# Attention and a routed expert layer on one core: the last two batches get their own row scratch and tile table, and their tail is dealt out between expert tiles

## The diff under test

- The rows of batches 14 and 15 go to a scratch of their own (`routed_b`), with a table of their own: 119 tiles for the first 14 batches and 23 for the last two, 142 in all where there were 136.
- The two rounds after the last batch are gone. The table of the first 119 tiles is worked out during batch 15, and SyncE issues the first 8 row loads at the end of the first block. What is left of batches 14 and 15 is called by `attention(j)` after (on TensorE before) tile j of the expert stage; one row scatter of GpSimd every fourth tile from 12 to 72.
- The first 88 tiles are written out instead of 8; SyncE's loads all are.
- The token's row is added whole and the weights are doubled, with four times the epsilon in the last layernorm, so GpSimd's halving of 128x128 is gone; it copies the weight column (128x1) that VectorE copied before.
- There is one buffer for the transposed rows in PSUM instead of two, and the row buffers are free for reuse only when the tile's output is made.

```diff
 P_RING = 8
+LATE = 2
 CAP = B * T + P
-TILES = 2 * B * T // P + E
+CAP_B = LATE * T + P
+TILES_A = 2 * (B - LATE) * T // P + E - 1
+TILES_B = 2 * LATE * T // P + E - 1
+TILES = TILES_A + TILES_B
 ROW = D + 2
 TOP_STEPS = 16
 SLOT_STEPS = 5
 V_COLS = R + 1
 
+RING = 8
+UNROLL = 88
...
-    routed_d = nc.dram_tensor("routed_d", (E * CAP + P, ROW), fp32, kind="Internal").ap()
+    routed_a = nc.dram_tensor("routed_a", (E * CAP + P, ROW), fp32, kind="Internal").ap()
+    routed_b = nc.dram_tensor("routed_b", (E * CAP_B + P, ROW), fp32, kind="Internal").ap()
...
                 elif k == 13:
                     dve.wait_ge(S["second_sb"], n.count(1, 1))
-                    step = nc.vector.tensor_scalar(weight_sum[:, :], second[:, :], 1.0, None, ALU.add)
+                    step = nc.vector.tensor_scalar(weight_sum[:, :], second[:, :], 0.5, 0.5, ALU.mult, ALU.add)
...
+            TABLE_STEPS = 14
+
+            def tile_table(dve, done, k, first, tiles, cap, base):
+
+                if k > 0:
+                    dve.wait_ge(done, k)
+                past_t, jump_t, table_t = past[:, 0:tiles, :], past_jump[:, 0:tiles, :], table_f[:, :, 0:tiles]
+                if k == 0:
+                    step = nc.vector.tensor_copy(next_row_i[:, :], next_row[0:1, :])
+                elif k == 1:
+                    step = nc.vector.tensor_tensor(count_e[:, :], next_row[0:1, :], base, ALU.subtract)
+                elif k == 2:
+                    step = nc.vector.tensor_scalar(tiles_i[:, 0, :], count_e[:, :], float(P - 1), None, ALU.add)
+                elif k == 3:
+                    step = nc.vector.tensor_scalar(tiles_i[:, 1, :], tiles_i[:, 0, :], P.bit_length() - 1, None, ALU.arith_shift_right)
...
+                    step = nc.vector.tensor_scalar(tile_row[:, first:first + tiles], table_t[:, 2, :], float(E * cap), None, ALU.min)
+                elif k == 14:
+                    step = nc.vector.tensor_copy(next_row[:, :], base_b[:, :])
+                step.then_inc(done, 1)
+
+            def store_pads(sp, routed, cap, rows):
+                for e in range(E):
+                    end = sp.value_load(next_row_i[0:1, e:e + 1], min_val=e * cap, max_val=e * cap + rows)
+                    sp.dma_start(routed[bass.ds(end, P), :], pad_rows[:, :]).then_inc(pads_stored, 16)
+
+            def load_tile(sp, t, used):
+                row = sp.value_load(tile_row[0:1, t:t + 1], min_val=0, max_val=E * (CAP if t < TILES_A else CAP_B))
+                if used:
+                    wait(sp, used, t - 7)
+                sp.dma_start(x_rows_sb[t % RING][:, :], (routed_a if t < TILES_A else routed_b)[bass.ds(row, P), :]).then_inc(rows_loaded[t % RING], 16)
+
             def schedule(engine, body):
 
                 def flags(n):
                     return 0 <= n < B, 0 <= n + 1 < B, n + 2 < B, 0 <= n - 1 < B, 0 <= n - 2 < B
-                for n in range(-2, B + 2):
+                for n in range(-2, B):
                     body(Batch(0, n), *flags(n))
 
             def maximum_at(b, s):
...
+                            if b.c == B - 1 and 14 <= s <= 14 + TABLE_STEPS:
+                                tile_table(dve, table_a, s - 14, 0, TILES_A, CAP, row_base[:, :])
...
                         spread = prev2 and cur and proj
                         if prev2 and cur and not proj:
-                            scatter(p2, 4, 8)
+                            for k in range(4, 8):
+                                pool.wait_ge(S["st_done"], b.count(STEPS, 14 + 2 * k))
+                                scatter(pool, p2, k, k + 1)
...
-                            scatter(p2, 2, 8)
+                            scatter(pool, p2, 2, 8)
 
                     schedule(pool, body)
+                    residual(pool, Batch(0, B - 1))
+                    places(pool, Batch(0, B - 2))
...
-                    sp.wait_ge(table_step, 1)
-                    for e in range(E):
-                        end = sp.value_load(next_row_i[0:1, e:e + 1], min_val=e * CAP, max_val=e * CAP + B * T)
-                        sp.dma_start(routed_d[bass.ds(end, P), :], pad_rows[:, :]).then_inc(pads_stored, 16)
-                    sp.wait_ge(pads_stored, 16 + 16 * E)
+                    sp.wait_ge(table_a, 1)
+                    store_pads(sp, routed_a, CAP, (B - LATE) * T)
+                    sp.wait_ge(pads_stored, 32 + 16 * E)
                     for n in range(2):
-                        sp.wait_ge(scattered[n], B // 2 * 8 * 16)
+                        sp.wait_ge(scattered[n], (B // 2 - 1) * 8 * 16)
+                    sp.wait_ge(table_a, TABLE_STEPS)
+                    for t in range(RING):
+                        load_tile(sp, t, None)
...
-                    step(0, u)
-                with engine.Fori(1, TILES // RING - 1) as i:
+                for t in range(UNROLL):
+                    step(*divmod(t, RING))
+                with engine.Fori(UNROLL // RING, TILES // RING) as i:
                     for u in range(RING):
                         step(i, u)
-                for u in range(RING):
-                    step(TILES // RING - 1, u)
+                for u in range(TILES % RING):
+                    step(TILES // RING, u)
+
+            def tile_index(i, u):
+
+                return i * RING + u if isinstance(i, int) else -1
+
+            def scattered_all(u):
+
+                return 16 * (TILES // RING + (u < TILES % RING))
...
                 def _(sp):
-                    def load(i, u):
-                        row = sp.value_load(tile_row[0:1, bass.ds(i * RING + u, 1)], min_val=0, max_val=E * CAP)
-
-                        wait(sp, M["half_done"], i * RING + (u - 7))
-                        sp.dma_start(x_rows_sb[u][:, :], routed_d[bass.ds(row, P), :]).then_inc(rows_loaded[u], 16)
-                    loop_tiles(sp, load)
+                    for t in range(RING, TILES):
+                        if t == 64:
+                            sp.wait_ge(table_b, 1)
+                            store_pads(sp, routed_b, CAP_B, LATE * T)
+                        if t == TILES_A:
+                            sp.wait_ge(table_b, TABLE_STEPS)
+                            sp.wait_ge(pads_stored, 32 + 2 * 16 * E)
+                            for n in range(2):
+                                sp.wait_ge(scattered[n], B // 2 * 8 * 16)
+                        load_tile(sp, t, M["y_done"])
...
                 def _(pe):
+                    def attention(j):
+
+                        if j == 0:
+                            pe.wait_ge(S["yn_sb"], n15.count(HG, 3))
+                            y_transpose(pe, n15, 3)
+                        elif j == 2:
+                            pe.wait_ge(S["yn_sb"], n15.count(HG, 4))
+                            y_to_rows(pe, n15)
+                        elif j == 4:
+                            pe.wait_ge(S["ynt_sb"], n15.count(1, 1))
+                            project_out(pe, n15)
+                        elif j == 7:
+                            pe.wait_ge(S["res_ready"], n15.count(1, 1))
+                            pe.wait_ge(S["top_step"], n14.count(TOP_STEPS, 13))
+                            rank(pe, n14)
+                        elif j == 13:
+                            pe.wait_ge(S["slot_step"], n14.count(SLOT_STEPS, 2))
+                            pe.wait_ge(S["x1_ready"], n15.count(QT, QT))
+                            x1_to_rows(pe, n15)
+                        elif j == 15:
+                            pe.wait_ge(S["x1t_sb"], n15.count(1, 1))
+                            gate(pe, n15)
+                        elif j == 24:
+                            pe.wait_ge(S["logits_sb"], n15.count(1, 1))
+                            pe.wait_ge(S["top_step"], n15.count(TOP_STEPS, 13))
+                            rank(pe, n15)
+
                     def x_transpose(i, u):
 
                         pe.wait_ge(rows_loaded[u], i * 16 + 16)
-                        nc.tensor.transpose(xt_ps[u % 2][:, :], x_rows_sb[u][:, 0:D], ident[:, :]).then_inc(M["xt_done"], 1)
+                        nc.tensor.transpose(xt_ps[:, :], x_rows_sb[u][:, 0:D], ident[:, :]).then_inc(M["xt_done"], 1)
 
                     def up(i, u):
                         pi, pu = before_last(i, u)
                         ni, nu = (i, u + 1) if u < RING - 1 else (i + 1, 0)
                         has_last = not (isinstance(i, int) and i == 0 and u < 2)
-                        has_next = not (isinstance(i, int) and i == TILES // RING - 1 and u == RING - 1)
+                        has_next = tile_index(i, u) != TILES - 1
+                        attention(tile_index(i, u))
                         if has_next:
+                            pe.wait_ge(M["xt_out"], i * RING + (u + 1))
                             x_transpose(ni, nu)
                         up(i, u)
                         if has_last:
...
 
                     x_transpose(0, 0)
                     loop_tiles(pe, step)
```

(117 more changed lines are left out.)

## The program it belongs to

```python
x = L0_attn_x                                  # (16, 512, 128) fp32
# attention: 16 heads, q and k heads mapped through V to rank 8, softmax, back through U and Wo
att = softmax(einsum('bhqr,bhkr->bhqk', q @ V, k @ V) / sqrt(8.0))
y = einsum('bhqk,bhkr->bhqr', att, v @ V) @ U.T
x = layernorm(x + y.transpose(0, 2, 1, 3).reshape(B, T, D) @ Wo.T + bo)
# expert layer: 8 experts, the best 2 for each token
topk_scores, topk_idx = top_k(softmax(x @ gate_w.T), 2)
topk_scores = topk_scores / sum(topk_scores, axis=-1, keepdims=True)
h = relu(einsum('td,ehd->teh', x, w1) + b1)    # HID = 512
expert_out = einsum('teh,edh->ted', h, w2) + b2
x = layernorm(x + einsum('ted,te->td', expert_out, combine))
```

## Baseline

| what | value |
|---|---|
| median of 3 runs (lowest to highest) | 1183.03 us (1179.2 to 1183.96) |
| profiled execution: time, span | 1178.9 us, 1177.1 us |
| TensorE matmul busy | 1031.5 us, 88% |
| VectorE busy | 970.8 us, 82% |
| ScalarE busy | 882.7 us, 75% |
| GpSimd busy | 587.4 us, 50% |
| mean granted TensorE clock | 0.964 |
| last attention product starts (from span start) | 829.27 us |
| first expert tile's weight copy | 866.19 us |
| last tile's result scattered, loads of the final sum issued | 1131.34 us, 1133.52 us |

### One profiled run, no edit

The page is one execution under the profiler, slowest core; times in us unless marked ns, Lnnn a source line. Parts: engine busy times, 40 slices in busy tenths (PEclk is TensorE's granted clock), DMA queues, the critical chain, the costliest instruction groups (busy, mean ns, idle before and its releaser), DMA issues. The chain is left out here.

```text
span 1177.1 us, 24412 instructions
## 1 busy us (share of the span) xinstructions
PE 1031.5 (88%) x7581; PEld 495.2 (42%) x7581; DVE 970.8 (82%) x2115; ACT 882.7 (75%) x1129; POOL 587.4 (50%) x823
## 2 busy tenths in 40 slices
PE   3578989999999999998999999897349999999967
PEld 1112223222222222222322222222249999999952
DVE  4778898999989989899899998991458888888845
ACT  1057878788788787887878878778259999999927
POOL 1223417346264372652734626314347777777745
PEclk9879999999999999999999999998669999999989
DMA  3633232241322423324224132200022222222246
GB/s 85 242 101 92 63 102 72 82 132 49 107 79 76 134 61 96 97 68 118 75 82 127 53 107 73 78 13 20 19 74 70 68 69 69 70 69 69 66 184 253
DMA packets 96420, 104.86 MB, mean 89 GB/s; under 512 B 21696, under 2 KB 73666, under 8 KB 96208
## 3 DMA queue, kind: packets, MB, share of 16 engines
q1 hardware_dynamic: 85872, 81.88, 24.0%
q0 software_dynamic: 8448, 16.93, 4.6%
q10 hardware_dynamic: 2016, 4.98, 1.2%
HBM read 56.06 MB, written 47.39 MB: 88 GB/s over the span
## 5 line engine op out<-in xcount | busy, mean ns | idle before, releaser
L753 DVE TENSOR_REDUCE row_max<-score_ps 128x2 f32<-128x1024 f32 x512 | 618.0, 1221 | 70.8 <-PE score_ps L552 68.1
L639 ACT ACTIVATE probs<-score_ps 128x1024 f32<-128x1024 f32 x512 | 521.3, 1022 | 134.2 <-PE score_ps L534 112.8
L800 POOL DMA_INDIRECT routed_d<-rows,slot_i x128 | 126.4, 988 | 318.7 <-DVE slot_i L722 272.2
L515 PE MATMUL av_ps<-probs,v_one 128*9 128x512 f32 x2048 | 271.0, 601 | 6.1 <-ACT probs L639 5.2
L552 PE MATMUL score_ps<-k_stack,q_stack 48*128 48x512 bf16 x1024 | 202.5, 392 | 54.7 <-ACT probs L639 26.4
L534 PE MATMUL score_ps<-q_stack,k_stack 51*128 51x512 bf16 x1024 | 201.4, 391 | 25.0 <-DVE row_max L753 20.8
L1058 ACT ACTIVATE w_cur<-experts 128x1156 f32 x136 | 158.4, 1167 | 38.0 <-issue 18.3
L534 PEld LDWEIGHTS score_ps<-q_stack,k_stack 51*128 51x128 bf16 x1024 | 49.2, 93 | 313.4 <-issue 161.2
L1154 POOL DMA_INDIRECT y_d<-y_out,place x136 | 136.8, 1006 | 44.8 <-issue 44.8
L1015 PE MATMUL up_ps<-xt_sb,w_cur 128*128 128x128 f32 x1088 | 145.5, 277 | 0.0
L1023 PE MATMUL down_ps<-w_cur,hidden_r 128*128 128x128 f32 x1088 | 143.4, 275 | 0.0
(11 more groups left out here) (171 smaller groups left out, 1050.8 us busy)
## 6 DMA issues: line engine op xcount, KB each, us to landing
k_stack<-k_stack_d SPq DMA_DIRECT2D x128, 96.0 KB, 2.5
q_stack<-q_stack_d SPq DMA_DIRECT2D x128, 96.0 KB, 2.6
x_rows_sb<-routed_d SPq DMA_DIRECT2D x136, 65.0 KB
q_stack_d<-q_parts SPq DMA_DIRECT2D x32, 192.0 KB
k_stack_d<-k_parts SPq DMA_DIRECT2D x30, 192.0 KB
experts<-expert_rows SPq DMA_DIRECT2D x1, 4624.0 KB, 15.1
x_t<-x_cols SPq DMA_DIRECT2D x16, 256.0 KB, 4.0
q_stack_d<-q_parts SPq DMA_DIRECT2D x32, 128.0 KB
```

What stands on the lines that cost most here:

```text
L515: last = nc.tensor.matmul(av_ps[32 * g:32 * g + V_COLS, :], v_one[n.parity][:, kb, HG * hg + g, :], probs[:, (2 * j + g // 2) % P_RING, g ...
L639: nc.scalar.activation(probs[:, s % P_RING, :, :], exp_bank(b, s)[:, :, :], ACT.Exp).then_inc(S["exp_done"], 1)
L753: nc.vector.tensor_reduce(row_max[:, m // (STEPS // 2), :, m % (STEPS // 2)], max_bank(b, s)[:, :, :], AX.X, ALU.max).then_inc(S["red_done ...
L800: nc.gpsimd.indirect_dma_start(routed_d, bass.IndirectOffsetOnAxis(ap=slot_i[n.parity][:, w, t:t + 1], axis=0), rows[n.parity][:, w, t, :] ...
```

## Measured

Run time stayed within half a per cent, down by 0.29%.

The changed kernel takes 1176.16 us (median of 20 runs, 1173.48 to 1178.8), the kernel before 1178.79 us beside it (median of 20, 1176.99 to 1183.96). The ratio is 0.9971, 95% interval 0.9963 to 0.998. It is 0.3% faster, about 3 us, where 13 us were forecast.

A forecast was written before the change was run, and what follows sets the result against it. TensorE was taken to set the pace of the expert stage, 1.89 us a tile. Terms: -31.5 - 1 + 11.4 + 4 + 3 + 1 = -13 us from 1183.03, so 1170 us, range 1159 to 1184.

The forecast's parts named there:

- The early start: Between attention and expert stage: first weight copy near 834.5 us instead of 866.19, about 31.5 us sooner.
- Less time at half clock: At the start of the expert tiles: TensorE idles less, saving perhaps 1 us of slow clock.
- Six more tiles: Expert stage: 142 tiles instead of 136 cost 6 x 1.89 = 11.4 us, as TensorE has no idle time in a tile.
- The pieces of attention between the tiles: Expert tiles: moved transposes, gate and ranks add about 4 us on TensorE; stalls from ScalarE and VectorE work add 3 us.
- The rival of the forecast: Some 40 tiles each 0.5 us longer as ScalarE never catches up: 20 us, not 3; ends near 1187; slower 0.09.
- The pad stores: SyncE's queue in the expert stage: eight pad stores ahead of load 64 cost 1 us.
- The halving of GpSimd: GpSimd's work in the expert tiles: off the path, so its removal brings nothing by itself.
- The starting point: Time of the kernel before, taken as 1183.03 us, from which 13 us were subtracted to give 1170 us.

## Afterwards

### Why the gain was a quarter of the forecast

The forecast was 13 us less, by an early start of the expert tiles that is partly paid back in them. The measured gain is 3 us (1178.79 to 1176.16 us, ratio 0.9971). The main cause of that outcome: the tiles do start 29.0 us sooner (first weight copy at 837.2 us for 866.2), and 26.5 us of it is given back, 21.4 in the tile stage and 5.1 at the very end (29.0 - 21.4 - 5.1 = 2.5 us, the difference of the two traced spans). The forecast had 31.5 us for the start, gave back 18.4 in the tile stage and nothing at the end. Two terms failed: a burst of pad stores (1 us forecast, 5.2 measured) and the closing of the last block (nothing forecast, 5.1 us measured). A start 2.7 us later than forecast is the third.

- **The early start, forecast near 834.5 us by counting SyncE's eight row loads.** The direction and nearly all of the size were right: 4.1 us between the last attention product and the first weight copy, where there were 36.9. It came at 837.2. The eight loads took 8.1 us, about as forecast (8.7), but began at 827.6 and not near 825, as they wait for the last early row scatter of GpSimd, which was issued at 824.5 and landed at 826.8; and after them the block took 1.5 us to close, where 0.8 were allowed. In all five kernels with the early start the first weight copy comes 12.7 us after that scatter. Two things were missed. The diff shows the first: the waits put between the four row scatters that are done during the last batch stand in the batch before it as well, and GpSimd, which works through them in order, then starts the split of the last batch's maxima 2.4 us later than in the kernel before, for which TensorE waits 1.8 us. With those four scatters in one go, the last batch began 47.4 us after its predecessor in place of 49.3; a gain in the time, 1169.18 for 1170.27 us, is not shown, as that execution had lost 1.2 us to a longer stretch of half clock at its start. The second is that the block can only close when GpSimd has drained, which ended 9.24 us after its last operation, at 836.1. SyncE's drain, behind its eight loads, ended at 835.9, so either of the two alone would have held the start.
- **Less time at half clock, forecast to give 1 us.** No such gain is seen in the tiles: the clock was at half for 5.3 us after the first transpose of rows before and for 5.6 us after. The 2 us that the start of the stage does give back come from another side: the first rows are there already, so that the first transpose starts 0.8 us ahead of the first weight copy and not 1.75 us behind it.
- **Six more tiles, forecast at 11.4 us.** Right. With eight tiles fewer, the number that these inputs fill, the kernel took 1160.4 us in place of 1176.16, 2.0 us for each (1.8 by the traced stage). Tiles that hold only pad rows are paid in full, as TensorE, which is the limit in a tile, does the whole work on them. This is the largest single thing that eats the early start.
- **The pieces of attention between the tiles, forecast at 4 us of TensorE and 3 us of stalls.** Right in the sum: the tiles up to number 24 are longer by 6.9 us together. The largest part is 2.3 us at tile 13, in which TensorE waits 1.5 us for the four scalings that ScalarE does one to a tile. ScalarE is not only short of time, with 0.1 us free in a tile: the first of the four had waited 1.9 us for GpSimd's shift. The rival of the forecast, that ScalarE never catches up, did not come true; from tile 26 to 62 every tile takes 1.9 us again.
- **The pad stores, forecast at 1 us.** This is the term of the tile stage that failed. Eight issues took 8.0 us of SyncE's queue ahead of load 64, which went out at 965.6, when its tile was due on TensorE at 964.1. TensorE waited 3.4 us, and then the granted clock was at 0.50 in place of 1.00 (1.2 and 2.4 GHz) for 3.4 us, in which eight products took 1.92 us in place of 1.06. Together the tiles lost 5.2 us. With one store after each of eight loads the kernel took 1170.27 us, 5.9 us less, and neither wait nor fall of the clock was left. The forecast gave no working for its 1 us; it missed that the loads behind the burst come late as well, and that slow products follow the stall.
- **The end of the launch, no term in the forecast.** The last scaling of the output ended 41.1 us after the loads of the final sum in both kernels, but the launch ended 7.6 us after it in the changed kernel and 2.5 us before. GpSimd's drain at the closing of the block took 10.12 us where it took 3.58. When the last five reciprocal roots were made by other engines, the drain was as long but came 9 us sooner, and the launch ended 2.5 us after the last scaling. So the drain is what costs the 5.1 us. The Trainium skill, VectorE: DVE Perf Modes, section The DRAIN you can't avoid, tells of drains from the runtime's preamble and postamble that take about 12 ns on all engines. Those are other drains, and no run here shows them; the ones told of here stand at the closing of the kernel's own blocks, and GpSimd's took 3.58 to 11.7 us. What makes it long stays open. It is no data transfer: no DMA packet of the core is under way in its last 5.7 us. The lighter operation of GpSimd and the written-out tiles each left it at 3.58 us when tried alone, and it is the same to 0.01 us in four kernels with the new attention tail. The spread scatters of batch 12 are not the cause either. The scatters to the second scratch can't explain it at the end of the attention block, which is long too (9.24 us behind the last operation) and holds none. Whether the count of indirect DMAs (112, 150 and 158 in blocks with the long drain, 128 and 136 with the short one) or something else brings it was not tried.
- **The halving of GpSimd, forecast as worth nothing.** Right: alone it gave a ratio of 0.9995 (0.9978 to 1.0012).
- **The starting point.** The forecast subtracted from 1183.03 us, the median of three runs; the median of 20 runs of the same kernel is 1178.79. So 4 us of the level were error of the base, which by luck hid part of the miss: the level is off by 6 us (1170 forecast, 1176.16 measured), the gain by 10.

### What to carry to other kernels

When work is moved forward across a barrier, ask for every engine what its last instruction in the block is and how long it takes to come to rest behind it; here GpSimd needed 2 to 9 us. That set the end of the launch and, level with SyncE's loads, the start of the tiles, though it had nothing to compute. A queue that feeds the limiting engine with a lead of a few tiles should not be given a burst as long as that lead: spread it, one for each load. And price padding by the full cost of a tile: two tables in place of one added six tiles and 11.4 us.

### What the runs showed of the hardware

- GpSimd's drain at the closing of a block has a length that goes with the program, not with the execution: behind its last operation 9.24 us in the five kernels with the new attention tail and 2.1 in the three without it at the closing of the attention block, and 9.08 (8.43 with 134 tiles) against 2.54 at the last one.
- The first weight copy comes 1.11 or 1.12 us after the end of GpSimd's drain in all eight kernels.
- A pause of 3.4 us in a stage where TensorE is otherwise always busy was followed by 3.4 us at half clock; of the 5.2 us that it cost in all, some 1.8 are from the slow products. The kernel with 134 tiles, which has the same burst, shows the same.
- The end of the attention differs by 4.4 us between the changed kernel and the one with 134 tiles, which has the same attention code. 1.1 us of it was there when the last batch began. The rest goes with where the half clock falls: with it from 824.9 to 831.7 the last product came at 833.1 us, and with no half clock between 790.8 and 831.7 at 828.8.
